# The second routing pass takes its row statistics block by block, and the expert stages multiply the first tile ahead of the second tile's transposes

## What was changed

In the second routing VectorE takes the statistics of blocks 0 and 1 ahead of the loop, each followed by its normalisation, and those of block b + 2 in step b, between the weighting of block b's rows and the wait for the shared expert's last products. A routing without a shared expert would take them just ahead of the normalisation; the kernel calls `route` with one only. In both expert stages TensorE makes the gate and up products of tile 0 ahead of the transposes of tile 1; the order of all later tiles is as before.

```diff
-                row_stats(0, TPB)
-                normalise(0)
-                row_stats(TPB, NT)
-                normalise(1)
+                for b in range(2):
+                    row_stats(b * TPB, (b + 1) * TPB)
+                    normalise(b)
                 for b in range(NB):
                     choose(b)
...
                     elif b < NB - 2:
+                        row_stats((b + 2) * TPB, (b + 3) * TPB)
                         normalise(b + 2)
                     place(b)
                     if shared:
                         weigh(b)
+                        if b < NB - 2:
+                            row_stats((b + 2) * TPB, (b + 3) * TPB)
                         dve.wait_ge(s["shared_done"], b + 1)
                         x = X[:, b * TPB:(b + 1) * TPB]
                         V.tensor_tensor(x, x, pS, ALU.add).then_inc(s["shared_added"], 1)
...
                 def step(t, first, last):
+                    if first:
+                        up(t)
                     if not last:
                         turn(t + 1)
-                    up(t)
                     if not first:
+                        up(t)
                         down(t + -1)
```

## What the kernel has to compute

```python
# x: 4096 rows of 256
x = x + ffn1(layernorm(x))          # ffn1 is _L1_ffn_ref
def _L1_ffn_ref(hidden_states, w_router, gate_up_proj, down_proj, w_gate, w_up, w_down):
    E, H, F, TOP_K = 16, 256, 512, 1
    x = hidden_states.reshape(-1, H)
    logits = x @ w_router.T
    _, top_idx = jax.lax.top_k(logits, TOP_K)
    mask = jax.nn.one_hot(top_idx, E, dtype=logits.dtype).sum(axis=1)
    scores = jax.nn.sigmoid(logits) * mask
    masked_inputs = scores.T[:, :, None] * x[None, :, :]
    gate, up = jnp.split(jnp.einsum('eth,ehf->etf', masked_inputs, gate_up_proj), 2, axis=-1)
    expert_out = jnp.einsum('etf,efh->eth', up * jax.nn.silu(gate), down_proj)
    shared = jax.nn.silu(x @ w_gate.T) * (x @ w_up.T) @ w_down.T
    return shared + expert_out.sum(axis=0)
```

## The kernel as it stood

| | us |
|---|---|
| time, median of 3 | 3093.94 (3090.39 to 3094.2) |
| profiled execution, its own time | 3091.93 |
| its span | 3089.6 |
| TensorE busy in it | 2583.6 (84%) |
| VectorE busy | 1874.4 (61%) |
| ScalarE busy | 1104.7 (36%) |
| GpSimd busy | 1352.2 (44%) |

### One profiled run, no edit

One profiled execution on the slowest core, in us unless ns is written; L12 is line 12 of the kernel. 1 busy time (PEld: TensorE's weight loads), 2 busy tenths in 40 slices (PEclk: granted clock), 3 DMA queues, 4 the chain that ended last, 5 costly groups with the idle time before them and its releaser, 6 DMA issues. The chain is left out here.

```text
span 3089.6 us, 35759 instructions
## 1 busy us (share of the span) xinstructions
PE 2583.6 (84%) x12150; PEld 1768.7 (57%) x12150; DVE 1874.4 (61%) x3694; ACT 1104.7 (36%) x1789; POOL 1352.2 (44%) x851
## 2 busy tenths in 40 slices
PE   6674499957999999996689797887978686997998
PEld 3331277746999999994234343343434244666997
DVE  6999779861222222224998999988999994331221
ACT  6776222211111111112564655646455431221111
POOL 0000135553333333331377869688696850113332
PEclk9887699978999999997899899998999897998999
DMA  3000101007999999886001010010010101116996
GB/s 118 0 0 0 47 21 35 28 21 260 324 326 324 324 327 326 311 309 217 28 28 35 35 34 34 22 42 28 35 35 27 35 27 35 42 42 254 352 348 235
DMA packets 95222, 391.71 MB, mean 127 GB/s; under 512 B 21750, under 2 KB 48902, under 8 KB 72832
## 3 DMA queue, kind: packets, MB, share of 16 engines
q1 hardware_dynamic: 73728, 348.32, 31.9%
q0 software_dynamic: 21376, 41.98, 3.8%
HBM read 361.41 MB, written 39.03 MB: 130 GB/s over the span
## 5 line engine op out<-in xcount | busy, mean ns | idle before, releaser
L1580 POOL TENSOR_TENSOR ss_h<-ss_h,ss_cs 128x2048 f32<-128x2048 f32 x127 | 574.5, 4526 | 65.3 <-DVE ss_h L1970 57.4
L1667 PE MATMUL ss_y<-ss_h,all_ident 128*128 128x512 f32 x1016 | 511.4, 651 | 72.2 <-POOL ss_h L1580 72.2
L1425 DVE TENSOR_TENSOR experts_in<-experts_sil,experts_pU 128x512 f32<-128x512 f32 x174 | 119.6, 687 | 629.3 <-PE experts_pU L1369 629.3
L1970 DVE TENSOR_TENSOR_SCAN ss_h<-ss_da,ss_c_h,ss_dbu 128x512 f32<-128x512 f32 x384 | 468.9, 1261 | 1.0 <-ACT ss_da L1824 0.8
L1667 PEld LDWEIGHTS ss_y<-ss_h,all_ident 128*128 128x128 f32 x1016 | 209.1, 209 | 341.6 <-issue 254.0
L1964 DVE TENSOR_TENSOR ss_dbu<-ss_dtx,ss_bB 128x512 f32<-128x512 f32 x512 | 325.7, 681 | 67.8 <-PE ss_bB L1657 67.5
L1824 ACT ACTIVATE ss_da<-ss_dt,ss_decay 128x512 f32<-128x512 f32 x512 | 326.5, 711 | 106.1 <-DVE ss_h L1970 57.1
L1369 PE MATMUL experts_pG<-experts_xt,experts_wa 128*128 128x128 f32 x2784 | 342.7, 277 | 1.5 <-DMA experts_wa<-in_w_all 1.5
L1369 PE MATMUL experts_pU<-experts_xt,experts_wa 128*128 128x128 f32 x2784 | 339.3, 275 | 0.0
L1369 PEld LDWEIGHTS experts_pG<-experts_xt,experts_wa 128*128 128x128 f32 x2784 | 328.0, 193 | 2.2 <-ACT experts_xt L1395 1.9
L1378 PE MATMUL experts_pY<-experts_wa,experts_in 128*128 128x256 f32 x1392 | 328.9, 379 | 0.0
(11 more groups left out here) (388 smaller groups left out, 3692.8 us busy)
## 6 DMA issues: line engine op xcount, KB each, us to landing
experts_wa<-in_w_all SPq DMA_DIRECT2D x174, 1536.0 KB, 8.9
ss_cs<-ss_c_rows SPq DMA_DIRECT2D x64, 512.0 KB, 3.5
ss_h<-moe_ys SPq DMA_DIRECT2D x5, 1024.0 KB, 7.9
all_x<-in_x SPq DMA_DIRECT2D x8, 512.0 KB, 9.1
gf_xb<-in_x SPq DMA_DIRECT2D x8, 512.0 KB, 3.9
moe_rows<-gf_rxn SPq DMA_DIRECT2D x8, 512.0 KB, 2.9
moe_rows<-route_xn SPq DMA_DIRECT2D x8, 512.0 KB, 3.8
moe_rows<-all_x SPq DMA_DIRECT2D x8, 512.0 KB, 3.7
```

Source lines behind the costliest of these rows:

```text
L1425: nc.vector.tensor_tensor(IN[t.two][:].rearrange("p f t -> p (f t)"), SIL[t.two][:], pU[t.two][:], ALU.mult)\
L1580: pool.tensor_tensor(h[:], h[:], CS[q % 2][:, n % GROUP].unsqueeze(1).to_broadcast([P, CI, BT]), ALU.mult)\
L1667: mm = pe.matmul(y[:, c], ident[:], H[(b * N + n) % RING][:, c], start=(n == 0), stop=(n == N - 1))
L1970: V.tensor_tensor_scan(H[step % RING][:, c], DA[step % AHEAD][:, c], DBU[:, c % 2], first, ALU.mult, ALU.add)\
```

## Measured

The edit hardly moved the run time (-0.35%).

The kernel with the change takes 3083.14 us (median of 8, 3080.39 to 3085.66) against 3094.17 us before (median of 8, 3090.39 to 3098.37). The ratio is 0.9965 with a 95% interval of 0.9956 to 0.9973: 11 us less, or 0.35%.

The account below looks back on a forecast made before the run. It took TensorE's wait for VectorE's statistics of 28 tiles at the second routing's start to be on the chain; 9.15 + 1.7 - 0.9 + 1.3 = 11.3 us less gave 3082.6 us, range 3078.5 to 3087.5.

Parts of the forecast that it names:

- The idle time at the start: Start of second routing: TensorE's 9.15 us idle ahead of block 1's transposes goes, as block 1 is normalised by 2568.25.
- The clock behind the idle time: Block 1's transposes and first four products, 1.94 and 3.53 us at a low clock after idling: about 1.7 us back.
- The price of the statistics in the loop: Second routing, six blocks: 4.85 us of statistics in 4.65 us gaps, the add 0.15 us later each, about 0.9 us lost.
- The expert stages: Second stage: tile 0's products 2.1 us sooner, tile 1's transposes and copy exposed 0.8 us, 1.3 gained; first stage: nothing.
- The ways to a slower kernel: Moved statistics beside GpSimd's index stores take 3 us more in six blocks, 18 us, about 3100.6 us; chance of slower 0.02.
- a clock that falls for another block or two: TensorE's clock may also fall for another block or two, costing 1 to 3 us.

## Looking back

### Why the prediction was right, and which of its terms were mis-sized

**The main cause.** The kernel is 11 us faster because TensorE no longer idles 9.15 us at the start of the second routing. There the transposes of block 1 waited for its normalisation, and this waited for the statistics of all 28 tiles of blocks 1 to 7 (14.55 us on VectorE). With only block 1's 4 tiles ahead (4.85 us) the rows are ready before TensorE is done with block 0's logits. With the routing part alone the kernel took 3083.93 us against 3095.64 (ratio 0.9960, interval 0.9947 to 0.9974), all of the gain. With the statistics of 16 tiles ahead TensorE idled 4.30 us and the ratio was 0.9978, between the two ends. The two rows of VectorE before that hold the 14.55 us, from the statistics of the 28 tiles to the normalisation behind them:

```profile
2561.94 9.24 DVE L76 BATCH_NORM_STATS2 route_stats<-all_x 128x6 f32<-128x256 f32 x28
...
2576.49 1.38 DVE L1166 TENSOR_SCALAR route_xn<-all_x,route_mv,route_rstd 128x256 f32<-128x256 f32 x4
```

**The idle time at the start.** The prediction took away all 9.15 us, from the length of a block's statistics plus its normalisation against the end of the logits. The trace after shows no wait there. This step held.

**The clock behind the idle time.** It expected 1.7 us back, as the transposes and first four products would no longer run at a low clock after idling. The mechanism came in part and the size was off: the transposes still took 1.95 us (1.94 before) and the first four products 3.05 us (3.53 before), about 0.5 us. TensorE had idled 12.14 us just ahead of block 0's transposes, and the low clock behind that idling was still in force: the logits in between took 3.59 us where later ones take 1.85, and the granted clock was 0.50, which is 1.2 GHz, from 2561.22 to 2571.50. The work only moved forward into this stretch. The Trainium skill says in "TensorE: Matmul & The Clock Gate", "Part 1: The HAM clock gate", that the throttled rate is the default and activity releases it. The trace agrees: behind the 12.14 us without work it ran at 0.50, and with work nearly without a gap it stood at 1.00 from 2572.42 to 2593.02. Removing the second of two idle times did not undo the first, and the granted clock of the stretch up to block 1's logits rose only from 0.72 to 0.78.

**The price of the statistics in the loop.** It expected 0.9 us, 0.15 in each of six steps, as 4.85 us of statistics go into a gap of 4.65. The wait ahead of the transposes grew by 0.31 us in five steps and by 0.46 in the first, 2.0 us in all: this term was less than half of what it measured. What it left out is that the statistics took 5.04 to 5.12 us in their new place. In each of the last five steps one tensor_scalar of 4 columns took 0.37 or 0.38 us and not 0.17, and ended within 0.05 us of the end of the GpSimd index issue (an indirect DMA, 0.96 us) that it ran beside.

The Trainium skill, "GPSIMD Engine Reference", "Specifications", says that GpSimd shares its SBUF interfaces with VectorE and that they contend when VectorE runs in a 2-port mode or has two SBUF inputs; "VectorE: DVE Perf Modes", "The perf-mode tier table (the rule you actually need)", gives float32 tensor_scalar in SBUF a 2x mode. The timing of the delayed instruction agrees with that, but running beside an issue is not enough to be delayed: in the same five steps the delayed one began 0.55 or 0.56 us into an issue, and a tensor_scalar of the same form that began 0.50 or 0.51 us into the next issue took 0.17 us.

Two runs tell the delay from the lack of room. With the statistics moved ahead of the shared expert's inner products, where no index issue runs, that instruction took 0.17 us and the wait was 0.96 us again. In the first step of the kernel with the routing part alone it took 0.17 us too, in the place of the whole change; the statistics took 4.84 us and the wait grew by 0.19 us, of which 0.08 are a later start of the weighting ahead of them. So of the usual 0.31 us about 0.20 are the delayed instruction and 0.11 the lack of room: the prediction's 0.15 was right for the room, and the delay stood in it only as an unlikely way to a slower kernel. That the shared interface causes the delay was not shown.

**Why those 2.0 us did not show.** The six steps took 164.42 us before and 164.23 after. A step at the high clock is 26.04 us with the short wait and 26.35 with the long one; one in which the clock fell, at the wait or in the transposes behind it, is 27.5 to 28.0. Before, one step of six kept the clock; after, two did, and that paid for the longer waits. With the waits short again in the earlier place one step kept it, and the six took 164.30 us. The counts repeated: two with the routing part alone (164.15 us), one with the expert part alone (164.49 us). Which steps keep the clock is not settled: with the statistics of 16 tiles ahead two did, with three short waits and three long ones, and the six took 163.56 us. So it is luck that 9.15 + 1.7 - 0.9 = 9.95 us, as predicted for the routing, met the measured 9.97. These are 9.15 for the idle time, 0.16 more up to the shared expert's first products, 0.48 in these, and 0.18 in the steps and behind them.

**The expert stages.** It expected 1.3 us from the second and nothing from the first. Counted from the stage's first gather tile 0's products did start 2.49 us sooner, but took 6.29 us up to the next transposes and not 5.13, as more of them ran at 1.2 GHz: the granted clock was 0.50 for the first 5.5 us of them, against 0.51 for 3.3 us before. The low clock itself lasted no longer, 6.7 us from tile 0's transposes on in both. Behind them tile 1's transposes and copy stood open for 0.86 us, where 0.22 us lay between the products before. So 2.49 - 1.16 - 0.64 = 0.69 us came through, and 0.30 of these are gathered rows that came sooner in that execution, not the order. From tile 0's transposes to tile 1's products it is 8.09 to 8.31 us in the four executions with the new order against 8.70 and 8.87 in the two with the old one, so the order gives 0.4 to 0.8 us there. The step that failed is the one that left the products' own length unchanged. In the first stage tile 1's products wait for weights in either order (0.83 us idle before, 0.88 after), and that stretch is 16.59 to 17.10 us in four executions with the new order against 17.03 and 16.77 with the old one: nothing, as predicted. With the expert part alone the time was 3095.64 us against 3095.64, ratio 1.0001, interval 0.9992 to 1.0010.

**The ways to a slower kernel.** It named 3 us more in each block for the moved statistics beside GpSimd's index stores. They did take longer there, but by 0.2 us. It also named a clock that falls for another block or two; the clock fell in four steps of six, where it had fallen in five.

### What to carry to other kernels

When an engine that only feeds the critical one computes something for the whole problem ahead of the first use, look at how much of it the first use needs; the gain is the idle time that it ends, here 9.15 us, and the rest goes into idle time elsewhere, here a gap of 4.65 us that 5.05 us of work just overfills. An idle time removed gives back clock only if no other idle time just ahead keeps the clock low: of 1.7 us expected here 0.5 came. Starting the critical engine's work sooner is worth little while its clock is still low and the work behind it loses its cover: here 2.19 us of earlier start became 0.39.

### What the runs showed of the hardware

- Less waiting did not mean less time: with waits of 0.96 us ahead of the transposes the granted clock fell in five of six steps (about 1.7 us each), with 1.27 us in four of six, and the six steps took 164.3 and 164.2 us. The counts repeated: one step of six kept the high clock in each of three executions with the short wait, two in each of two executions with the long one.
- Work moved forward into a low-clock stretch does not shorten it: behind the idle time ahead of the second expert stage the clock was low for 6.7 us from tile 0's transposes on with either order, and more of tile 0's products fell into that time. In the four executions with the new expert order the first tile's up products of the second expert stage took 2.66 to 2.89 us, in the two with the old order 1.95.
- A tensor_scalar on 4 columns, 0.17 us elsewhere, took 0.37 us when it began 0.55 or 0.56 us into a GpSimd indirect DMA issue of 0.96 us, in five steps; one that began 0.50 or 0.51 us into the next issue took 0.17 us.
